# Attention weights transposed as pairs of 64-row tiles instead of full 128-row tiles

## The edit

Each 128x128 transpose becomes two of 64 rows: rows 0 to 63 of a head go to the first bank, rows 64 to 127 to the second, at the same columns, with a 64x64 part of the identity as moving operand. The two chunks of a round lie in the left and right halves of both banks. One signal `T{r}` stands for a round's two chunks; ScalarE's two copies wait for it, and each gathers its chunk from both banks. The first chunk's transposes also wait until the second chunk's scores have been read from the banks. The strings in `ORDER` for all engines are replaced (not shown, they are only digits for lanes).

```diff
 NARROW = {
-    "pe": "kv xnT q s0 T0 T1 s1 T2 T3 pv oP oT out",
+    "pe": "kv xnT q s0 T0 s1 T1 pv oP oT out",
...
 STAGE = {
     "L1": {
-        "pe": "kv0 xnT q0 s0 T0 T1 pv0 out0 q1 kv1 s1 T2 T3 pv1 out1",
+        "pe": "kv0 xnT q0 s0 T0 pv0 out0 q1 kv1 s1 T1 pv1 out1",
...
+def transposes_rows(pe, m, t, c):
+
+    for j in range(CH):
+        for half in range(2):
+            rows, at = slice(half * P // 2, (half + 1) * P // 2), (CH * c + j) * P // 2
+            last = pe.transpose(t.ab[:, half, at:at + P // 2], t.e[c][rows, j, :], m.ident[rows, rows])
+    return last
...
@@ pe_heads
         for c in (2 * r, 2 * r + 1):
             pe.wait_ge(*t.act.at(p, f"{l}.p{c}"))
-            transposes(pe, t.ab[:, c % 2, :], t.e[c % 2].rearrange("p h s -> p (h s)"), CH, m.ident[:]
-                       ).then_inc(*t.pe.tell(p, f"{l}.T{c}"))
+            if c % 2 == 0:
+                pe.wait_ge(*t.dve.at(p, f"{l}.e{c + 1}"))
+            last = transposes_rows(pe, m, t, c % 2)
+            if c % 2:
+                last.then_inc(*t.pe.tell(p, f"{l}.T{r}"))
             yield
@@ pe_wide
         for half in range(2):
             pe.wait_ge(*t.pool.at(p, f"{l}.n{2 * r + half}"))
-            transposes(pe, t.ab[:, half, :], t.e[half].rearrange("p h s -> p (h s)"), CH, m.ident[:]
-                       ).then_inc(*t.pe.tell(p, f"{l}.T{2 * r + half}"))
+            if half == 0:
+                pe.wait_ge(*t.act.at(p, f"{l}.p{2 * r + 1}"))
+            last = transposes_rows(pe, m, t, half)
+            if half:
+                last.then_inc(*t.pe.tell(p, f"{l}.T{r}"))
             yield
...
+def act_weights(act, t, c, dst):
+
+    src = t.ab[:, :, c * BANK // 2:(c + 1) * BANK // 2].rearrange("p r (h s) -> p h r s", h=CH)
+    return act.activation(dst.rearrange("p h (r s) -> p h r s", r=2), src, ACT.Copy)
...
@@ act_heads
         for c in (2 * r, 2 * r + 1):
-            act.wait_ge(*t.pe.at(p, f"{l}.T{c}"))
+            act.wait_ge(*t.pe.at(p, f"{l}.T{r}"))
             if c == 1:
                 act.wait_ge(*t.pool.at(p, f"{l}.keys1"))
-            act.activation(t.eTs[c].rearrange("p h s -> p (h s)"), t.ab[:, c % 2, :], ACT.Copy
-                           ).then_inc(*t.act.tell(p, f"{l}.eT{c}"))
+            act_weights(act, t, c % 2, t.eTs[c]).then_inc(*t.act.tell(p, f"{l}.eT{c}"))
             yield
@@ act_wide
         for half in range(2):
-            act.wait_ge(*t.pe.at(p, f"{l}.T{2 * r + half}"))
-            act.activation(t.eTs[half].rearrange("p h s -> p (h s)"), t.ab[:, half, :], ACT.Copy
-                           ).then_inc(*t.act.tell(p, f"{l}.eT{2 * r + half}"))
+            act.wait_ge(*t.pe.at(p, f"{l}.T{r}"))
+            act_weights(act, t, half, t.eTs[half]).then_inc(*t.act.tell(p, f"{l}.eT{2 * r + half}"))
             yield
```

More of the change, by code:

```diff
@@ L166 @@
     "pe": (
[L167 to L196, removed]
@@ L197 @@
-        "a79c95b875a6bc6c798968c56bab576c9659656b575cba86ca65a86596b5ab87956c87695cb57b7ab96a6c87ba8ac5687968"
+        "2132123121311431223311312313221321324330211121000132223130023101110100013013013132123132300121332002"
+        "3121331332210232012210233123013101303220113213230113210213312301020202110331102233233220020123332102"
+        "1312202010211001101210021021320031023021020303113223120010022133121321302103103012213123021101231230"
+        "1313200211323120132200230303220223132123100120220123303013010330020101203313321120011031023230210131"
@@ new lines @@
+        "3132200321001221332213213133031012231202033112301321020321312320111301303220020023230322320301213031"
+        "3031022221031013033011201211002120121003230203010320312312001030221212331321330130312230211201303202"
+        "1103121311200230210113100322023032231220303210312033132210230213013001130123331002112102001023023020"
+        "3011322121232312123213300020321313213203102132102033112313210213031202131321311003221022023320232003"
+        "3102312321231003030132120101201303302012312002102102010103132012303011032100003132323121201032310101"
@@ new lines @@
+        "3013031033202110212311120212301321210321202131110223003230332221032031202021231303201221231013301330"
+        "3321032031021332003301100211020103202302130300123200321221223012103131021021331231231103202103321312"
+        "0212012133231322002101130310032202023332001201330132212023031031313030001013323130021102110020120323"
+        "0203113220100203123221310201200131201230231101233330201132101210021202330301322113321003122020231123"
+        "2301002332231121210101303223231001102231320021302320331312010130232211321332312323132112132132312312"
@@ new lines @@
+        "0103120020113132003021131001203310213102013320303023213132113031220321120102302012323100101323123132"
+        "3230032131010132203030231322012101203121231020322110233130032301130102130132010131230120002013213122"
+        "3003211301322300201120133201201230212003321021230322102313101031022302012131323023121020133130102102"
+        "0233020310231013130322032101031221320032012312100302110221330203020131321320123103103020212301031022"
+        "1321001223201120120320311210321021310302312132110133032020210103130223213210302302300103102323102120"
@@ new lines @@
+        "2330302102113310323010223132002102132333100232022033110310233031121031030210310231233003102213200132"
+        "2020113021232031121331023121000323032213023111312020301110302320112320010130130102321212023310303202"
+        "3132001022122300220303030132120013322131213302311031301031021321233003022132131002202011023102323112"
+        "1033002131021323032202130113131220302112130023231110331302012010203301303231031123030322321322001023"
+        "3230012020133013202322311032102300031012321200302132001320313012230202132102013023110133203231213031"
@@ new lines @@
+        "2201321301302232212010210133132222010210330130223021130121231212020230131331030212223031300102012010"
+        "3130231123132030110032213201322131200210232300120101302303211230300322012303110313213203210213023233"
+        "0011103321302210233201313010322302110112123133231230121012033100102132122013032301130102303110123121"
+        "3120330227028080223272320023803a8737a78900780339a03087908a983387379a03893a3709087a09c78b9a89a7bc708a"
+        "0bc87bac89a8b09cbc8708ab08cabc78bc79ab980a8a07acb09ba79a789ca7800ac0789b78a0b8a0909bc8bcb9657b6a5a9c"
@@ L198 @@
+        "b76cb5c656c596b5a9cb67c5a65976595cb6ab8c768965ca5cb9678689b5ac56c96ba5b65c659ca5ab6c9c756b575c96a576"
+        "78a8c696bc57c579ba6b65958acb6856c69759a5b65ba87c68596ca56ba68595b78967c56bc57b7ab96a6c87ba8ac5687968"
         "5c976cb695abc57b5965c86b75a6596758bc596cb565"
@@ L200 @@
     "dve": (
[L201 to L220, removed]
@@ L221 @@
-        "8bc8799cab980a87c8b9ab79c88ab7a8c0b9a8b78ab79abcc890cbaa7076a75c695bc65b6c59ab6957c6ac567959c89b7a65"
-        "8b956c6859bcb6565ab65cc9a6c56bc59ca6957b86c56ab75c9a6b5c87b56a57ca6798a859856c65cb67979679a65b5c6c8b"
-        "5c69a865b95a76bcb5876ca69b585b6c76a5b679875a6b5698cba76ca5895c668b57957c56b9acb56786595cb65"
+        "2012313412431432144314142313133120211112112101332121013231332131033230230212320032323210011203202000"
+        "1101320331100012233321330301222031221123011211013210103131332131002210123213020302212112220321323203"
@@ new lines @@
+        "2230331230011202000310310231011010000230220100132232312201123013013321311031211301210102212213120020"
+        "2002302123213013232032321332333313013132002300021011330032110100203012200310230232033122320311310103"
+        "1213102110130201122123210013310332002212102212320213322332303131302312300230000013120130310101020302"
+        "2013003322021202021303113112013113131120103021131212002201230220130312213232032312323023323130132013"
+        "3200020013010123123302012010003000122020322303102033132331130111002131121021121322210120301212223220"
@@ new lines @@
+        "3020112303030121231032230331233232031310010003003301102010303103020120110302101022302323121212111233"
+        "1013113201130130312122001122032002112322122301230213233320332013333302213001321300202030030200131010"
+        "2102320113311222003021322323102011301313210131311302101031221221003012210022321233001213302321330232"
+        "3332130131200320203300010102010301032031120102101302220231322230111210333003233132000223202100301210"
+        "1231013113233121120301020020022322123321300132110313033313201023221201130011231033303200100320122022"
@@ new lines @@
+        "3210131333312130101002011311202212302221323031002103010231213310332133201320120202320012110012103230"
+        "0303103321223220123100100312113003133211301120212302212023200200123132113021310213332013020132230310"
+        "1221100320013002103230223323210301213100001112311033132302212232023001002002321313011323133033213021"
+        "2032202131100001201032301330312032210221010301021310133231032120210030202100220320132213310321313130"
+        "3213032102320202013010121001032313303212232021310100030131331312021130123202021302220300202313320233"
@@ new lines @@
```

(98 more changed lines are left out.)

## What the kernel has to compute

```python
def attention(q_in, ctx):                       # L0, L2, L3 and self: head width 16; L1: head width 64
    q, k, v = heads(q_in @ Wq + bq), heads(ctx @ Wk + bk), heads(ctx @ Wv + bv)
    att = softmax(einsum('bhqd,bhkd->bhqk', q, k) * scale, axis=-1)
    return merge(einsum('bhqk,bhkd->bhqd', att, v)) @ Wo + bo
x = x + tanh(g_xattn[0]) * attention_L0(layernorm(x), ctx);  x = x + tanh(g_ffn[0]) * ffn_bit(layernorm(x))
x = x + tanh(g_xattn[1]) * attention_L1(layernorm(x), ctx);  x = x + tanh(g_ffn[1]) * ffn_experts(layernorm(x))
x = x + tanh(g_xattn[2]) * attention_L2(layernorm(x), ctx);  x = x + tanh(g_ffn[2]) * ffn_self_attention_and_mixture(layernorm(x))
x = x + tanh(g_xattn[3]) * attention_L3(layernorm(x), ctx);  x = x + tanh(g_ffn[3]) * ffn_lora(layernorm(x))
```

## The kernel as it stood

| what | value |
| --- | --- |
| measured time, median of 3 | 2757.68 us |
| the profiled execution, its own time | 2766.47 us |
| its span in the trace | 2765.2 us |
| granted TensorE clock, mean of the span | 0.985 |
| TensorE (PE) busy | 2572.4 us, 93% |
| VectorE (DVE) busy | 2178.5 us, 79% |
| ScalarE (ACT) busy | 1667.6 us, 60% |
| GpSimd (POOL) busy | 1138.0 us, 41% |
| share of the chain that ended last | PE 46%, DVE 34%, POOL 8%, ACT 6% |
| copies of transposed chunks (ACT, L1226) | 256 + 256, mean 597 and 598 ns |

### Profiler output for the unedited kernel

One profiled execution on the slowest core, in us unless ns is written; L12 is line 12 of the kernel. 1 busy time (PEld: TensorE's weight loads), 2 busy tenths in 40 slices (PEclk: granted clock), 3 DMA queues, 4 the chain that ended last, 5 costly groups with the idle time before them and its releaser, 6 DMA issues.

```text
span 2765.2 us, 60903 instructions
## 1 busy us (share of the span) xinstructions
PE 2572.4 (93%) x23748; PEld 2107.8 (76%) x23748; DVE 2178.5 (79%) x4794; ACT 1667.6 (60%) x4537; POOL 1138.0 (41%) x1981
## 2 busy tenths in 40 slices
PE   6798989898899999898999999999999999999999
PEld 4686878677677877777788777788887778788777
DVE  6779697878688686977777677778878787878998
ACT  3575766666566666766566556556656565655544
POOL 2142323323433544334554454434333343435776
PEclk9899999999999999999999999999999999999999
DMA  5000000000011221100011221100000000000110
GB/s 190 5 19 14 19 11 18 17 13 21 13 44 43 72 71 47 32 15 22 15 55 49 70 79 40 38 25 20 9 27 22 13 22 17 24 3 24 35 33 26
DMA packets 84168, 92.15 MB, mean 33 GB/s; under 512 B 15332, under 2 KB 77288, under 8 KB 83880
## 3 DMA queue, kind: packets, MB, share of 16 engines
q1 hardware_dynamic: 75432, 59.91, 7.0%
q0 software_dynamic: 8448, 28.34, 3.5%
HBM read 65.36 MB, written 22.85 MB: 32 GB/s over the span
## 4 chain that ended last, share of the span: by engine, by line
PE 46%; DVE 34%; POOL 8%; ACT 6%; issue 4%; DMA 1%; SPq 0%; DVEq 0%; POOLq 0%; ACTq 0%
PE psum L377 10%; PE psum L353 9%; PE psum L346 8%; DVE tiny L730 5%; PE psum L403 5%; DVE big L738 4%; PE psum L415 2%; PE psum L370 2%; PE psum L532 2%; DVE big L817 2%; PE psum L360 2%; DVE big L821 2%; ACT big L1263 2%; DVE xn L711 2%; PE psum L367 2%
## 5 line engine op out<-in xcount | busy, mean ns | idle before, releaser
L377 PE MATMUL psum<-ident,big 128*128 128x128 f32 x2784 | 423.6, 283 | 38.8 <-ACT big L1219 16.2
L1219 ACT ACTIVATE big<-big 128x512 f32<-128x512 f32 x512 | 313.3, 630 | 206.7 <-DVE big L738 205.3
L377 PEld LDWEIGHTS psum<-ident,big 128*128 128x128 f32 x2784 | 316.5, 143 | 118.4 <-ACT big L1219 43.5
L1382 POOL TENSOR_SCALAR tiny<-mv 128x1 f32<-128x1 f32 x224 | 55.8, 249 | 735.4 <-DVE mv L701 733.3
L730 DVE TENSOR_REDUCE tiny<-psum 128x8 f32<-128x1024 f32 x256 | 312.4, 1220 | 46.9 <-PE psum L403 42.0
L738 DVE TENSOR_TENSOR big<-psum,tiny 128x512 f32<-128x512 f32 x512 | 329.9, 686 | 8.8
L403 PE MATMUL psum<-head_keys,small 64*128 64x256 f32 x2048 | 289.9, 403 | 29.8 <-ACT small L1174 11.2
L1399 POOL TENSOR_TENSOR head_keys<-big,head_rows 128x512 f32<-128x512 f32 x256 | 267.0, 1055 | 0.2
L403 PEld LDWEIGHTS psum<-head_keys,small 64*128 64x128 f32 x2048 | 186.0, 189 | 83.2 <-issue 57.8
L1424 POOL TENSOR_TENSOR big<-big,tiny 128x512 f32<-128x512 f32 x128 | 135.5, 1062 | 238.8 <-DVE tiny L773 238.2
L1263 ACT ACTIVATE big<-psum,tiny 128x128 f32<-128x128 f32 x512 | 181.8, 384 | 41.5 <-DVE tiny L768 41.2
(11 more groups left out here) (334 smaller groups left out, 6598.7 us busy)
## 6 DMA issues: line engine op xcount, KB each, us to landing
ctxT<-in_ctxT SPq DMA_DIRECT2D x64, 128.0 KB, 2.2
after_L_xattn<-x SPq DMA_DIRECT2D x64, 128.0 KB, 1.7
mixture_out<-spare SPq DMA_DIRECT2D x46, 128.0 KB, 1.8
x_in<-in_x SPq DMA_DIRECT2D x32, 128.0 KB, 2.2
mixture_in<-xn SPq DMA_DIRECT2D x32, 128.0 KB, 1.7
x_in<-after_L_xattn SPq DMA_DIRECT2D x32, 128.0 KB, 2.1
w_bits<-after_L_xattn SPq DMA_DIRECT2D x32, 128.0 KB, 2.1
spare<-in_L_w SPq DMA_DIRECT2D x2, 1024.0 KB, 6.5
```

Of the source, the lines that this page charges most:

```text
L377: last = pe.transpose(bank[:, k * P:(k + 1) * P], src[:, k * P:(k + 1) * P], identity)
L1219: last = act.activation(flat, flat, ACT.Exp, scale=DH ** -0.5)
```

## On the chip

New time over old: 0.9957, so close to no change.

The kernel takes 2746.07 us (median of six runs, 2739.58 to 2752.83) against 2757.34 us for the one before in the same runs: a ratio of 0.9957, 95% interval 0.994 to 0.9974. It is faster by 11 us, where 85 were forecast. The time lies inside the forecast's range (2615 to 2750), close to its end; but a gain of 0.4% is under 2% and so counts as the same, which the forecast gave a chance of 0.05.

A forecast was written before the change was run, and what follows sets the result against it. The prediction took TensorE to bound the kernel nearly everywhere: 0.20 us saved a chunk gives 128 us, of which about 85 arrive after later copies, VectorE and latency take their part. It forecast 2673 us, range 2615 to 2750.

The forecast's parts named there:

- the new waits: First copy of each round waits for both chunks' transposes, some 0.4 us later in each round of a lane.
- TensorE bounds the kernel nearly everywhere: Whole kernel: TensorE busy 2572.4 of 2765.2 us, so its attention-round savings mostly come off the end, 85 of 128 us.
- What a tile costs inside a group: Attention-round transposes: 0.03 us per 64-row tile with overlapping weight loads, so eight take 0.43 us against 0.66.
- The rival: Attention-round transposes: loading 128 weight columns keeps each tile at 0.059 us or more, TensorE gains nothing; slower had chance 0.12.
- What a chunk saves: TensorE's attention-round transposes: 0.20 us saved for each of 640 chunks, 128 us in all.
- The forecast's case for a slower kernel: Whole kernel: tiles save TensorE nothing, later copies and new order cost a little, about 2775 us; chance 0.12.
- ScalarE's copies: ScalarE's copies in the attention rounds: they keep their 512 elements and their 0.6 us.

## Looking back

### Why the forecast had the way right and the gain far too large

**The main cause.** The 64-row tiles take some 70 us of work off TensorE where 128 were forecast, and of these 70 only 21 come off the time, because TensorE's work is only part of what sets the end. Both numbers are from two kernels that differ in nothing but the transposes and the copies' addresses (same waits, same order of turns): the work at full clock falls from 2530.1 to 2460.3 us and the time only from 2767.7 to 2746.1. The other 49 us are still there as idle time, up from 196.8 to 222.1 us, and as a lower clock: the engine was busy at 1.2 GHz for 125.8 us instead of 77.3, which costs 24 us. Of the tiles' 21 us the new waits (both copies of a round wait for both chunks, the first transposes for the second chunk's scores) then take back 13, while the order made anew gives 5: 5 + 21 - 13 = 13, against 11 measured.

**"TensorE bounds the kernel nearly everywhere", so what it saves "should mostly come off the end": this step failed.** It was read from a busy share of 93% and slices at 90% or more, and the forecast let 85 of 128 us arrive, two thirds; three tenths did (21 of 70). A busy share tells how full an engine is, not that others wait for nothing else. Transposing every tile twice added 136 us of work (2460.3 to 2596.6) and 71 us of time, so half of it counts there. What takes TensorE's place is in part VectorE. With its maximum cut to an eighth of the keys, 1220 ns to 288, the tiles were worth 48 us of 79 us of work (2523.9 to 2445.3), six tenths. The rest of the lost share was not separated: it may be the fixed order of turns, which was made for the full maximum, or the lanes' own latency.

**What a tile costs inside a group: right.** The forecast was 0.03 us a tile; sixteen take 0.71 us, that is 0.033. The rival, that each of the 5120 loads of 128 columns holds its tile up to 0.059 us, would have made sixteen take 1.1 us. The loads of the two row halves do overlap. The Trainium skill (TensorE: Matmul & The Clock Gate, Part 3) says that a weight load overlaps a matmul in flight only when the row groups differ; the trace agrees for the tiles, with that 0.033 us a tile, but not with the "only": full transposes use all rows, and eight of them started within 0.82 us, one every 0.117, though each load takes 0.14.

**What a chunk saves: too large, the term that was mis-sized.** The forecast took 0.20 us a chunk, 128 us in all. The transposes' own busy time did fall by 114 us (369.3 to 254.9, 0.18 a chunk), but the engine's work by only 70, or 0.11 a chunk. The sum had no price for the change between instructions of 128 rows and of 64, and tiles that stand between full matmuls bring two such changes. The same turns in the same order, first with full transposes, then with tiles:

```profile
2323.96 1.05 PE L346 MATMUL psum<-xnT,w_selfk 128*128 128x128 f32 x8
2324.85 1.04 PE L384 MATMUL psum<-ident,big 128*128 128x128 f32 x8
2325.72 1.06 PE L346 MATMUL psum<-xnT,w_selfq 128*128 128x128 f32 x8
2326.62 1.03 PE L353 MATMUL psum<-w_selfv,xnT 128*128 128x256 f32 x4
```

```profile
2300.89 1.05 PE L346 MATMUL psum<-xnT,w_selfk 128*128 128x128 f32 x8
2301.87 0.77 PE L386 MATMUL psum<-ident,big 64*128 64x64 f32 x16
2302.57 1.16 PE L346 MATMUL psum<-xnT,w_selfq 128*128 128x128 f32 x8
2303.57 1.03 PE L353 MATMUL psum<-w_selfv,xnT 128*128 128x256 f32 x4
```

From the first row's start to the last's it takes 2.66 us with full transposes and 2.68 with tiles: nothing is saved. The tiles' own group is 0.27 us shorter, but the first tile starts 0.20 us after the last full matmul's start, not 0.11, the next group 0.15 us after the last tile, and that next group is itself 0.10 us longer. The kernel before had shown it: behind four full transposes (started at 1001.24 us, 0.66 long, the last of them 0.273) the first score tile of 64 rows started at 1001.83, 0.20 us after the last transpose. Next to score tiles of 64 rows the tiles spare a change instead of adding one:

```profile
2176.14 1.13 PE L410 MATMUL psum<-head_keys,small 64*128 64x256 f32 x8
2177.20 1.09 PE L384 MATMUL psum<-ident,big 128*128 128x128 f32 x8
2178.13 1.95 PE L346 MATMUL psum<-xnT,w_up 128*128 128x128 f32 x16
```

```profile
2156.02 1.14 PE L412 MATMUL psum<-head_keys,small 64*128 64x256 f32 x8
2156.99 0.66 PE L386 MATMUL psum<-ident,big 64*128 64x64 f32 x16
2157.58 2.05 PE L346 MATMUL psum<-xnT,w_up 128*128 128x128 f32 x16
```

Here the last group starts 1.99 us after the first with full transposes and 1.56 with tiles, and as it is 0.10 longer behind tiles, 0.33 are saved. Over the places where both traces have full clock and no wait (371 of 640 chunks, from the start of the last instruction ahead to that of the second behind), the medians are 0.34 us saved for two chunks behind score tiles (47 places) and 0.04 for two between instructions of 128 rows (58), and 0.105 lost for one chunk alone between such (36). The mean is 0.105 us saved a chunk, 67 us for 640, close to the 70 us of the work. That the change of rows is what costs is read from these starts; no run changed it alone.

**The clock: not in the sum.** In the kernel after, TensorE's granted clock fell from 2.4 to 1.2 GHz behind stretches with long waits, which the forecast had not priced. Stretches of the kernel after (bounds in us, then length and each engine's busy us, granted clock):

```profile
2358.00:2368.00 10.00, 10.00 (x151) 8.23 (x144) 4.17 (x10) 5.96 (x14) 2.11 (x3) 1.00 0.48 115
2368.00:2371.80 3.80, 1.69 (x13) 0.82 (x10) 3.55 (x10) 0.90 (x3) 2.58 (x6) 1.00 0.00 0
2371.80:2385.40 13.60, 11.24 (x56) 9.53 (x58) 8.87 (x14) 6.07 (x16) 5.71 (x12) 0.50 0.00 0
```

```profile
2370.50 0.44 PE L377 MATMUL psum<-ident,small 128*128 128x128 f32 x2 [1.63 <-DVE small L761]
```

The engine worked for 1.69 of 3.80 us, waiting 1.63 us of that for VectorE, which was busy for 3.55; then it ran 13.6 us at half clock. The Trainium skill says of this gate (TensorE: Matmul & The Clock Gate, Part 1) that it is throttled by default and that activity releases it; the trace agrees, with the clock of 0.50 behind the idle stretch. So the tiles' saving is lost in two places: 25 us as idle time and 24 as clock. The total of idle time alone does not set the second: with tiles and the shortened maximum TensorE was idle for 191.6 us and busy at 1.2 GHz for 98.4, in the kernel before 192.9 and 71.7. When the tiles were done twice, idle fell to 180.3 us and busy time at 1.2 GHz to 79.3.

**The new waits: right in size, and smaller than the tiles' gain only in the new order.** The forecast said that copies would wait some 0.4 us longer in each round. With full transposes in the new order, all copies together waited 71 us for transposes with the old waits (30.4 + 24.2 + 16.6) and 164 with the new (93.6 + 70.6), 0.29 us more in each of the 320 rounds, and this cost 13 us of time. With the tiles and the order of before (19 ScalarE turns swapped so that nothing blocks) the kernel took 2862.9 us, 104 more than before: copies waited 219 us for transposes (140.4 + 78.4) instead of 96, and TensorE was idle for 295.2 us. The forecast's case for a slower kernel, in which "the later copies and the new order cost a little", had the sign of the order wrong: full transposes with the old waits ran 5 us faster in it, and the change could not do without an order made for it. That the waits could be kept apart, each copy waiting for its own chunk, was not tried, as ScalarE would then read a bank while TensorE writes it. The Trainium skill (PSUM — Partial Sum Buffer, PSUM bank collisions raise a hardware error) names that an error; no run here shows it.

**ScalarE's copies: right.** They take 597 to 598 ns from two banks as from one.

### What to carry to other kernels

A busy share of 93% is no proof of a bound where another engine stands at 79% and lanes pass work between both: before forecasting, lengthen the operation that is to be shortened and see how much of it comes out as time, and allow for less than that share when it is shortened (here a half and three tenths). Price a group of small matmuls from the last start ahead of it to the second start behind it, with the neighbours that it will have. Short runs of 64-row instructions between full ones can cost more than they save; next to other 64-row ones they save most. This change, which merges two signals into one, needed its order of turns made anew, and the same relief on the second engine was worth more with the first one's in (63 us against 36).

### What the runs showed of the hardware that had not been expected

- A change between instructions of 128 rows and of 64 rows costs TensorE time: from one start to the next it is 0.11 us between full transposes or matmuls of 128 moving columns, 0.20 from a full one to one of 64 rows, and 0.15 from the last tile to a full one, where tiles are 0.033 apart (medians where nothing waits and the clock is full).
- Eight full transposes between full matmuls, replaced by sixteen tiles of 64 rows, gave nothing in the place shown (2.66 us before, 2.68 after, with their neighbours) and 0.04 us in the median of 58 such places. Behind score tiles of 64 rows the same replacement saved 0.34 us (median of 47).
- Sixteen transposes of 64 rows and 128 columns with 64 moving columns keep a pace of 0.033 us each with their weight loads, though one such load lasts 142 ns.
- With 25 us more of idle time, TensorE's busy time at 1.2 GHz rose from 77.3 to 125.8 us.
- VectorE's maximum over 128x8 groups takes 1220 ns for 128 elements a group and 288 ns for 16.
